# Retention with a ternary feed-forward network: transposes of q and k ahead of the down product, k rotated a step earlier, the state's share last in attention

**Trace summary.** One profiled execution on the slowest core, in us unless ns is written; L12 is line 12 of the kernel. 1 busy time (PEld: TensorE's weight loads), 2 busy tenths in 40 slices (PEclk: granted clock), 3 DMA queues, 4 the chain that ended last, 5 costly groups with the idle time before them and its releaser, 6 DMA issues.

```text
span 1028.9 us, 35109 instructions
## 1 busy us (share of the span) xinstructions
PE 930.8 (90%) x14983; PEld 525.4 (51%) x15110; DVE 811.8 (79%) x1440; ACT 692.4 (67%) x670; POOL 624.7 (61%) x903
## 2 busy tenths in 40 slices
PE   2457899999999999999999999999999999999986
PEld 2334455555555555555555555555555555555532
DVE  4799788787878787888878888887887788787753
ACT  4796666766676667666766776677667766776662
POOL 3768566765676667566755766676667656766200
PEclk9998999999999999999999999999999999999999
DMA  9942434443444444444434443444344434442333
GB/s 349 376 105 55 94 97 94 105 105 98 94 105 103 99 95 107 98 103 94 107 89 94 109 102 94 95 112 101 94 95 110 103 95 96 108 104 54 63 77 71
DMA packets 211563, 111.86 MB, mean 109 GB/s; under 512 B 173392, under 2 KB 189776, under 8 KB 210384
## 3 DMA queue, kind: packets, MB, share of 16 engines
q1 hardware_dynamic: 211408, 109.61, 42.4%
HBM read 50.86 MB, written 16.78 MB: 66 GB/s over the span
## 4 chain that ended last, share of the span: by engine, by line
PE 49%; DVE 27%; ACT 11%; issue 8%; DMA 2%; SPq 2%; POOL 1%; DVEq 0%; ACTq 0%; POOLq 0%
PE gu_ps L898 14%; PE gu_ps L910 13%; DVE pmax L616 10%; PE at_ps L822 6%; PE at_ps L924 6%; DVE ffn L610 6%; ACT ffn L440 6%; ACT qkT L394 4%; DVE amax L593 3%; PE at_ps L838 2%; PE at_ps L849 2%; PE gu_ps L862 2%; DMA tab<-in_tables 2%; DVE hstep L631 1%; DVE hqs L636 1%
## 5 line engine op out<-in xcount | busy, mean ns | idle before, releaser
L440 ACT ACTIVATE ffn<-ffn,hqs 128x2048 f32<-128x2048 f32 x64 | 128.3, 2005 | 212.0 <-DVE hqs L636 212.0
L898 PE MATMUL gu_ps<-wgu,xqT 128*128 128x512 bf16 x1022 | 244.4, 382 | 6.9 <-ACT ffn L435 6.6
L910 PE MATMUL gu_ps<-wgu,xqT 128*128 128x512 bf16 x900 | 216.6, 380 | 25.4 <-issue 25.3
L924 PE MATMUL at_ps<-stage_up 128*128 128x512 bf16 x1023 | 232.9, 381 | 4.9 <-DMA stage_up<-ffn 3.6
L560 DVE TENSOR_TENSOR sm<-at_ps,causal_sb 128x1024 f32<-128x1024 f32 x128 | 150.7, 1219 | 71.8 <-PE at_ps L822 71.8
L337 POOL TENSOR_TENSOR ve<-mv,eps 128x1 f32<-128x1 f32 x64 | 15.2, 238 | 298.9 <-DVE mv L588 298.9
L610 DVE TENSOR_TENSOR ffn<-gu_ps,ffn 128x1024 f32<-128x1024 f32 x128 | 155.8, 1217 | 28.5 <-PE gu_ps L910 17.6
L435 ACT ACTIVATE ffn<-gu_ps,sgu 128x1024 f32<-128x1024 f32 x128 | 142.0, 1109 | 46.9 <-PE gu_ps L898 45.4
L898 PEld LDWEIGHTS gu_ps<-wgu,xqT 128*128 128x128 bf16 x1024 | 96.2, 98 | 122.6 <-ACT ffn L435 28.8
L924 PEld LDWEIGHTS at_ps<-stage_up 128*128 128x128 bf16 x1024 | 100.5, 98 | 114.0 <-DMA stage_up<-ffn 4.1
L616 DVE TENSOR_REDUCE pmax<-ffn 128x1 f32<-128x1024 f32 x128 | 155.0, 1211 | 2.3
(11 more groups left out here) (80 smaller groups left out, 1242.4 us busy)
## 6 DMA issues: line engine op xcount, KB each, us to landing
x_sb<-in_x SPq DMA_DIRECT2D x64, 256.0 KB, 2.7
out<-ffn SPq DMA_DIRECT2D x64, 256.0 KB, 2.7
c_sb<-in_ctx SPq DMA_DIRECT2D x64, 128.0 KB, 2.2
c_sb<-in_ctx SPq DMA_DIRECT2D x128, 64.0 KB, 2.4
tab<-in_tables SPq DMA_DIRECT2D x8, 512.0 KB, 10.9
ffn<-in_w_gate_t SPq DMA_DIRECT2D x4, 1024.0 KB, 10.5
stage_up<-in_w_up_t SPq DMA_DIRECT2D x4, 1024.0 KB, 15.9
ffn<-in_w_down_t SPq DMA_DIRECT2D x4, 1024.0 KB, 8.5
```

The source lines that it names most:

```text
L440: a.activation(pr[:, t.k % 2, :], pr[:, t.k % 2, :], ACT.Copy, scale=hqs[:, t.k % 2:t.k % 2 + 1], bias=MAGIC).then_inc(h_rounded, 1)
L898: last = mm(gu_ps[:, 0, 512 * c:512 * (c + 1)], xqT[:, t.k % 4, k, :], wg[:, k, 1024 * half + 512 * c:1024 * half + 512 * (c + 1)], start= ...
L910: last = mm(gu_ps[:, 1, 512 * c:512 * (c + 1)], xqT[:, t.k % 4, k, :], wu[:, k, 1024 * half + 512 * c:1024 * half + 512 * (c + 1)], start= ...
L924: last = mm(dn_ps, hqT[:, t.k % 2, k, :], wd[:, k, :], start=(k == 0), stop=(k == KB - 1))
```

**Old kernel.**

| what | value |
|---|---|
| time of the profiled execution | 1030.73 us |
| its span, clock granted to TensorE | 1028.9 us, 0.995 of full speed |
| TensorE matmuls busy | 930.8 us (90%) |
| VectorE busy | 811.8 us (79%) |
| ScalarE busy | 692.4 us (67%) |
| GpSimd busy | 624.7 us (61%) |
| share of the chain that ended last | PE 49%, DVE 27%, ACT 11%, issue 8% |

**Reference program.**

```python
# x, ctx: (16, 512, 512) float32; 16 heads of 32
def retention(Q, K, V):                      # Q = layernorm(x), K = V = ctx
    q = xpos(split(Q), downscale=False)      # x*cos + rot(x)*sin, pairs of neighbours
    k = xpos(split(K), downscale=True)
    scores = einsum('bhsd,bhtd->bhst', q, k) * D      # D = gamma**(n-m) for n >= m, else 0
    return einsum('bhst,bhtd->bhsd', scores, split(V))
def bitlinear(x, w):                         # per token: round(x*127/max|x|); weights: -1, 0, 1
    return einsum('bsi,oi->bso', act_quant(x), weight_quant(w))
x = x + retention(layernorm(x), ctx, ctx)
h = layernorm(x)
x = x + bitlinear(silu(bitlinear(h, w_gate)) * bitlinear(h, w_up), w_down)   # 512 -> 2048 -> 512
```

**Patch.** Four orders of work change. On TensorE the transposes of q and k for the next tile stand ahead of the down product, and in every chunk but a sequence's first the part of attention with the state comes last, behind the late queries and the new state's product. On GpSimd k is rotated one tile further ahead, behind the first normalization's small operations and ahead of the second's. On ScalarE the copy of q and k comes ahead of the rounding of h. On VectorE the scaling of x comes ahead of the state's update, and the statistics of the second normalization ahead of finish. No operation is added or removed.

```diff
--- before.py
+++ after.py
@@ -370,15 +370,15 @@
 
             def step(s):
                 n = s + LAG
-                if (n + 1).exists():
+                if n.k == -1:
                     rotate_k(n + 1)
-                if (n + 1).exists() and not (n.k == -1):
+                elif (n + 1).exists():
                     rotate_q(n + 1)
                 if (n + 2).exists():
                     norm1(n + 2)
+                    rotate_k(n + 2)
                 if n.exists():
                     norm2(n)
-
 
             norm1(Tile(0))
             steps(step)
@@ -504,11 +504,10 @@
                 if (n - 1).exists():
                     round_x(n - 1)
                     convert_x(n - 1)
-                if s.exists():
-                    round_h(s)
                 if (n + 1).exists():
                     copy_qk(n + 1)
                 if s.exists():
+                    round_h(s)
                     convert_h(s)
 
             steps(step)
@@ -752,10 +751,10 @@
                     mask_scores(n, 0)
                 if s.exists():
                     product(s, 0)
-                if n.exists():
-                    update_state(n)
                 if (n - 1).exists():
                     scale_x(n - 1)
+                if n.exists():
+                    update_state(n)
                 if s.exists():
                     max_h(s, 0)
                     floor_h(s)
@@ -764,10 +763,11 @@
                     scale_h(s)
                 if n.exists():
                     residual(n)
+                if n.exists():
+                    ln2_stats(n)
                 if (s - 2).exists():
                     finish(s - 2)
                 if n.exists():
-                    ln2_stats(n)
                     ln2_wait(n)
                 if s.exists():
                     scale_y(s)
@@ -836,18 +836,17 @@
                     for j in range(HPG):
                         rows = early_rows(g)
                         mm(attn_block(g, j)[:, 0:SUB], c_sb[rows, slot, P * g + HD * j:P * g + HD * (j + 1)],
-                           sm[rows, j, P * g:P * g + SUB], start=True, stop=False, skip_group_check=True)
+                           sm[rows, j, P * g:P * g + SUB], start=True, stop=(n.chunk() == 0), skip_group_check=True)
 
             def attend_state(n):
                 c = n.chunk()
-                if c == 0:
-                    return
                 wait(pe, state_updated, n.states(c))
                 for g in range(GR):
                     for j in range(HPG):
                         r = slice(HD * j, HD * (j + 1))
-                        mm(attn_block(g, j), st[r, (c - 1) % 2, HD * g:HD * (g + 1)],
-                           qT[r, P * g:P * (g + 1)], start=False, stop=False, skip_group_check=True)
+                        last = mm(attn_block(g, j), st[r, (c - 1) % 2, HD * g:HD * (g + 1)],
+                                  qT[r, P * g:P * (g + 1)], start=False, stop=True, skip_group_check=True)
+                return last
 
             def state(n):
                 slot = n.k % 4
@@ -868,14 +867,20 @@
                 for g in range(GR):
                     for j in range(HPG):
                         last = mm(attn_block(g, j)[:, SUB:P], c_sb[:, slot, P * g + HD * j:P * g + HD * (j + 1)],
-                                  sm[:, j, P * g + SUB:P * (g + 1)], start=False, stop=True, skip_group_check=True)
-                last.then_inc(attn_done, 1)
+                                  sm[:, j, P * g + SUB:P * (g + 1)], start=False, stop=(n.chunk() == 0),
+                                  skip_group_check=True)
+                return last
 
             def attend(n):
                 attend_early_queries(n)
-                attend_state(n)
-                state(n)
-                attend_late_queries(n)
+                if n.chunk() == 0:
+                    state(n)
+                    last = attend_late_queries(n)
+                else:
+                    attend_late_queries(n)
+                    state(n)
+                    last = attend_state(n)
+                last.then_inc(attn_done, 1)
 
             def transpose_attn(n):
 
@@ -964,10 +969,10 @@
                     up(s, 1)
                 if n.exists():
                     transpose_attn(n)
+                if (n + 1).exists():
+                    transpose_qk(n + 1)
                 if (s - 2).exists():
                     down(s - 2)
-                if (n + 1).exists():
-                    transpose_qk(n + 1)
 
             pe.wait_ge(consts_set, 6)
             steps(step)
```

More of the change, by code:

```diff
@@ L754, in step @@
                     product(s, 0)
+                if (n - 1).exists():
+                    scale_x(n - 1)
                 if n.exists():
                     update_state(n)
-                if (n - 1).exists():
-                    scale_x(n - 1)
                 if s.exists():
```

**Outcome.** Faster: a run takes 1.0% less time than it did.

The changed kernel takes 1021.02 us (median of 4 runs, 1020.68 to 1021.37) against 1032.22 us before (median of 4). The ratio is 0.9895, with a 95% interval of 0.9878 to 0.9912: 11.2 us less. The profiled execution has a span of 1018.9 us where it had 1028.9.

What follows compares the result with a forecast made beforehand. The prediction took TensorE to bound the steady part. It summed 14 us won for the copy less two costs of 3 us to 8 to 9 us won, forecasting 1023.5 us, range 1012 to 1033.

Steps and rivals of the forecast that it cites:

- The bound and its ceiling: Steady part: TensorE bounds it at about 14.6 us a step; its wait for the q and k copy offers about 19 us.
- the 64 pauses of 0.42 us: Ahead of the scores on TensorE: 27 us of the 45.8 us of idle is no wait and can't be won.
- The term of 14 us for the copy: ScalarE's copy of q and k, ahead of rounding h, fits into idle and leaves the chain: 14 us won.
- a guess of 5 for the start: Of the 19 us of TensorE's wait for the copy, perhaps 5 belongs to the kernel's start.
- The chain: Maximum, scale, round, copy, scores: the sequence ahead of the scores that the copy of 1 us would leave.
- The first chunk's wait: First chunk of a sequence: the second up product waits for the later state update, about 0.2 us in 16 steps, 3 us.
- The start cost: At the start, the second normalization's small operations between k's and q's rotations add some 3 us before weights are rounded.
- the feared wait for q: Transposes ahead of the down product wait for q; with late tables as the alternative, 0.1 to 0.2 us a step.
- the forecast's way to 1039 us: Transposes wait for q, or late tables hold rotations and some 10 us at the start is lost; slower had chance 0.10.
- the two costs: The first chunk's later state update, 3 us, and the second normalization between rotations at the start, some 3 us.

**Why the prediction was right.**

**The cause.** Before, a loop of three engines ran longer than TensorE's own work. It went from the product for the new state on TensorE through VectorE (state's update, maximum of x, maximum of h, second product, second maximum, scale of h) and ScalarE (rounding of h, copy of q and k) to the scores of the next tile, and took 14.99 us in second and third chunks and 14.43 in first ones; fourth chunks update no state and were bound by TensorE already. The change takes the copy out of that loop. What remains is TensorE's own step of 14.73 us in second and third chunks, and in first ones 14.33 us, of which 0.08 is a wait for the state's update. Four steps fell from 58.85 to 58.14 us, over the steady part 9.9 of the 10.0 us by which the profiled spans differ. With the transposes, the copy and k's rotation moved, and VectorE and attention left in their old order, four steps took 58.18 us and the kernel 1021.42 us, against 1034.72 us of the kernel before timed beside it: this part of the change is enough by itself.

**The bound and its ceiling held.** The prediction said that TensorE bounds the steady part and that only its waiting for the copy could be won, at most 19 us. For method the Trainium skill (Perfetto Trace Analysis, Optimization Strategy) has one find the gaps on the engine that is being optimized, and what they wait for; in this trace that finds the copy. The idle ahead of the scores' weight loads fell from 45.8 to 33.3 us, and the 64 pauses of 0.42 us, counted as no wait, were still there afterwards, 27.6 us put down to no releaser. (A regular step was 14.7 us on average, not 14.6.) The Trainium skill (Perfetto Trace Analysis, Identifying the Most-Contended Engine) warns that matmul busy share is no measure of how near TensorE is to its limit, and the trace agrees: it was 90% before and 90% after, with 10 us gone.

**The term of 14 us for the copy was too large.** It came from 19 less a guess of 5 for the start. Tile by tile, 11 of the 19 us lie ahead of the first eight tiles and 8 in the rest, and 7.6 of those 8 were won. Moving the copy, the transposes and k's rotation is worth 58.85 - 58.18 = 0.67 us per four steps, some 9 to 10 us.

**The chain was told too short.** The prediction named maximum, scale, round, copy, scores, and saw the swap on VectorE only as a cost. The chain began further up, at the state's update, ahead of which the scale of x had no need to wait. With the kernel before and that swap alone, four steps took 58.26 us, 0.59 of the 0.71 us won, and the kernel 1027.52 us against 1034.72. So two cuts of one loop are in the change, and each is nearly enough. Together, with attention in its old order, they leave four steps at 58.26 us, no less than the swap alone: with the first cut made, VectorE's new order is a small loss.

**The first chunk's wait was real and smaller.** Forecast 0.2 us a first chunk, 3 us in all. TensorE does wait for the state's update there, and with the old order on VectorE the step is 14.26 instead of 14.34 us (both with the transposes, the copy and k moved, and attention in its old order): 0.08 x 16 = 1.3 us. The medians of these two kernels differ by 1.6 us.

**The start cost what it was said to, by the part that was named.** GpSimd's second normalization stands between k's and q's rotation, and q's begins at 46.12 us instead of 43.43 with the old order on GpSimd; that order puts the scores of the ninth tile 3.0 us sooner. The forecast was 3 us. Against the kernel before, the start lost 1.3 us and not 3; what won 1.7 us back isn't shown. Part may be TensorE's clock: between 80 and 100 us the granted clock was 0.85 before, 0.91 after and 0.92 with GpSimd's old order. These are single traces, and two of one kernel differed by 1.5 us at this point, with granted clocks of 0.91 and 0.74 in that stretch, so neither size is sure.

**Attention's order was left out of the sum.** Query times state as the last part is worth 0.12 us per four steps, some 1.8 us; with the old order in attention and everything else changed the kernel took 1023.04 us, 2.0 above the change, though the two were timed in different sets.

**k a step ahead does carry the rest, but not by far.** The prediction said that it clears GpSimd for an early q. With it q was rotated 2.05 us before its transposes began (597.48 and 599.53 us of a third chunk's step), so the feared wait for q, one half of the forecast's way to 1039 us, did not arise. Without it the transposes wait in a loop of 14.58 us from one second normalization to the next. That exceeds TensorE's work in first and fourth chunks alone, where steps are 14.58 and 14.59 us instead of 14.33 and 14.35, and the kernel took 1026.81 us against 1034.72 of the kernel before. An expectation of 1040 us or more for that kernel was wrong: it put the loop at about 15 us, over TensorE's work in every chunk.

So the way, the place and the nearness of the number (1023.5 forecast, 1021.02 measured, inside 1012 to 1033) are borne out by the mechanism. Part of the nearness is luck: the copy's term was 4 to 5 us too high, the two costs together 3.4 us too high, and 1.8 us of attention's order and about 1.4 us of unexplained pauses were not in it. Its terms as written add to 8 us won, and the forecast is 9 under the time before.

**What to carry to other kernels.**

When a step repeats, write down the loops that close over it (each engine's own work, and each chain that leaves an engine and comes back one step later) and compare their lengths: the step is the longest one, per kind of step, and shortening a loop wins only down to the next. Here 14.99 us fell to 14.76 or 14.77, whichever link was cut, as TensorE's own step stood there. Before an order is changed in two places, see whether both cut the same loop, since the second may only bring its cost. Look at a wait tile by tile before its sum is spread over all steps, since most of it can lie at the start. A wait row names the last link; follow the chain of waits back until it returns to where it started.

**What was not expected of the hardware.**

TensorE paused at times with nothing to wait for in the profile: 1.60 and 1.80 us in one trace of a kernel, absent in the next trace of the same kernel, while steps around them agree to 0.01 us. Another kernel, that with GpSimd's old order, paused for 1.30 us in the same place as the second of them. Another pause stands in every kernel near tiles 34 and 35, from about 0.7 us above the regular steps in all to 2.0.

The trace's packet records point at late loads of instructions. The page of the profile lists 119 of them (queue q8, 1.95 MB, so 16 KB each), one for about 255 of TensorE's 30400 recorded instructions. The pauses of 1.60 and 1.80 us ended 1.34 and 1.50 us behind the landing of such a load (407.44 to 408.77, 424.06 to 425.56 us), that kernel's 1.45 us behind one (421.12 to 422.57), and those near tiles 34 and 35 of every kernel 1.2 to 1.5 us behind one. In the trace without the two pauses the load that had landed at 424.06 came at 419.96. What makes a load late isn't shown by any run here.

At the start VectorE and GpSimd slow each other. VectorE's narrowing of 2048 columns of weights took 1.19 us at 32.60 us of the kernel after, with GpSimd idle, and 2.29 us at 42.60 us of the kernel before, beside rotations; the first part of q's, at 43.77 us, took 2.24 us where 1.27 is usual. The Trainium skill (SBUF — State Buffer, Who interferes with whom) has the two share a pair of ports under an exclusive lock, and the trace agrees in kind. VectorE's float32 products, which read one operand from PSUM, did not slow in the steady part (1217 ns on average before, 1220 after), though in the kernel after k's rotation runs beside the second of them.
